# Steady step re-ordered on TensorE and VectorE in an image tokenizer with linear attention and routed experts

**Trace summary.** One profiled execution on the slowest core, in us unless ns is written; L12 is line 12 of the kernel. 1 busy time (PEld: TensorE's weight loads), 2 busy tenths in 40 slices (PEclk: granted clock), 3 DMA queues, 4 the chain that ended last, 5 costly groups with the idle time before them and its releaser, 6 DMA issues. The chain is left out here.

```text
span 472.2 us, 13300 instructions
## 1 busy us (share of the span) xinstructions
PE 427.0 (90%) x4174; PEld 331.8 (70%) x4175; DVE 267.7 (57%) x905; ACT 229.9 (49%) x562; POOL 292.1 (62%) x346
## 2 busy tenths in 40 slices
PE   3578899999999999998899999999999999999990
PEld 2455556666666665654446766778999999999990
DVE  1237999999999699999855551101333333333330
ACT  2445667777777477775453433243323332233320
POOL 4347656667676566676433667731777777776771
PEclk9668999999999799999779999999999999999996
DMA  8941002323333032111102329433787888888830
GB/s 299 351 142 55 20 11 76 103 78 103 103 82 101 18 98 74 52 30 52 52 16 55 107 83 297 129 87 80 233 263 239 275 249 264 252 259 246 262 102 0
DMA packets 48502, 63.76 MB, mean 135 GB/s; under 512 B 6278, under 2 KB 37512, under 8 KB 48322
## 3 DMA queue, kind: packets, MB, share of 16 engines
q1 hardware_dynamic: 43778, 54.32, 38.0%
q0 software_dynamic: 4384, 8.06, 5.5%
q10 hardware_dynamic: 288, 0.70, 0.4%
HBM read 49.11 MB, written 12.27 MB: 130 GB/s over the span
## 5 line engine op out<-in xcount | busy, mean ns | idle before, releaser
L664 POOL DMA_INDIRECT out<-work,token_buf x48 | 48.9, 1019 | 22.3 <-issue 19.8
L655 POOL DMA_INDIRECT work<-base_rows,token_buf x48 | 49.0, 1022 | 17.0 <-issue 13.5
L1532 DVE TENSOR_TENSOR work<-quad,const_sb 98x784 f32<-98x784 f32 (+1 forms) x48 | 50.5, 1052 | 7.6 <-PE quad L1083 7.4
L994 PE MATMUL bank<-x_sb,patch_w_sb 128*128 128x196 f32 x180 | 49.2, 375 | 6.1 <-DMA patch_w_sb<-in_patch_w 6.1
L1430 PE MATMUL quad<-w_sb,x_sb 128*128 x384 | 50.8, 275 | 0.0
L1413 PE MATMUL bank<-row_t,w_sb 128*128 128x128 f32 x384 | 50.8, 275 | 0.0
L607 POOL DMA_INDIRECT sorted_rows<-packed,slot_of x41 | 40.0, 976 | 16.0 <-issue 12.4
L1430 PEld LDWEIGHTS quad<-w_sb,x_sb 128*128 128x128 f32 x384 | 46.7, 192 | 0.2 <-issue 0.2
L1413 PEld LDWEIGHTS bank<-row_t,w_sb 128*128 128x128 f32 x384 | 46.7, 192 | 0.0
L952 ACT ACTIVATE row_t<-bank 128x128 f32<-128x128 f32 x48 | 13.3, 278 | 68.0 <-PE bank L1400 68.0
L1037 PE MATMUL bank<-qkv_w_sb,xin_t 128*128 128x384 f32 x96 | 43.6, 539 | 2.6 <-ACT xin_t L780 1.4
(11 more groups left out here) (154 smaller groups left out, 938.1 us busy)
## 6 DMA issues: line engine op xcount, KB each, us to landing
w_sb<-in_w SPq DMA_DIRECT2D x48, 512.0 KB
x_sb<-in_x SPq DMA_DIRECT2D x15, 588.0 KB, 4.3
token_buf<-sorted_rows SPq DMA_DIRECT2D x48, 66.0 KB
rows<-base_rows SPq DMA_DIRECT2D x10, 256.0 KB, 4.4
base_rows<-rows SPq DMA_DIRECT2D x10, 256.0 KB, 3.6
w_sb<-in_w SPq DMA_DIRECT2D x1, 2048.0 KB, 9.2
base_rows<-rows SPq DMA_DIRECT2D x16, 98.0 KB
base_rows<-rows SPq DMA_DIRECT2D x16, 64.0 KB
```

What stands on the lines that cost most here:

```text
L655: nc.gpsimd.indirect_dma_start(out=base_c[:, off % 4, :], out_offset=None, in_=base_rows, in_offset=bass.IndirectOffsetOnAxis(ap=id_of(off ...
L664: nc.gpsimd.indirect_dma_start(out=out_rows, out_offset=bass.IndirectOffsetOnAxis(ap=id_of(off), axis=0), in_=fin_c[:, off % 4, :], in_off ...
L994: mm = nc.tensor.matmul(patch_ps(i), patch_w_sb[:, k, :], x_sb[:, i % 3, k, :], start=(k == 0), stop=(k == KC - 1))
L1532: nc.vector.tensor_tensor(probs[0:w, t % 2, :, 0:w].rearrange("p (r e) n -> p r e n", e=2), score_ps(t), const("causal")[0:w, 0:w].unsquee ...
```

**Starting point.**

| | before |
|---|---|
| median of 3 runs | 479.81 us (472.6 to 480.39) |
| the profiled execution, its span | 474.09 us, 472.2 us |
| PE busy, share of the span | 427.0 us, 90% |
| DVE busy | 267.7 us, 57% |
| POOL busy | 292.1 us, 62% |
| ACT busy | 229.9 us, 49% |
| window 100 to 120 us: PE, DVE, ACT, POOL busy | 19.50, 18.80, 14.14, 12.80 us of 20 |

**Task.**

```python
h = tok(x)                      # patch products, four shifted copies, layer norm
h = concat([h, txt], axis=1)    # 16 x 324 x 128
X = layernorm(h)
q, k, v = xpos(X @ Wq), group_norm(xpos(X @ Wk)), X @ Wv      # 8 heads of 16
q = silu(q)
msr = einsum(q, k) * decay_matrix(S)                           # causal, 0.9 ** (n - m)
h = h + relu(einsum(msr, v) + X)
X = layernorm(h)
h = h + expert_of(top1(X @ gate_w.T))(X) + gelu(X @ sw1.T) @ sw2.T
```

**Patch.** Only the order of calls within the step of TensorE and of VectorE changes. On TensorE the first mix stands ahead of the token products; the third scores stand ahead of the turned rows; the second mix stands ahead of the first projection and the first turn-back; and the last patch product stands behind the first scores. On VectorE the third mask stands ahead of the sixth operation of `newton`. The orders of the last images are not touched.

```diff
             def step(n, at):
+                if at(4):
+                    mix(n - 4, 0)
                 if at(1):
                     tokens(n - 1)
                 if at(4):
-                    mix(n - 4, 0)
+                    scores(n - 4, 2)
                 if at(2):
                     turn_xin(n - 2)
                 if at(4):
-                    scores(n - 4, 2)
                     mix_input(n - 4, 1)
+                    mix(n - 4, 1)
                 if at(2):
                     qkv(n - 2, 0)
                 if at(4):
                     turn_back(n - 4, 0)
-                    mix(n - 4, 1)
                 if at(0):
                     patches(n, 0)
...
                 if at(5):
                     turn_normed(n - 5)
+                if at(3):
+                    scores(n - 3, 0)
                 if at(0):
                     patches(n, 5)
-                if at(3):
-                    scores(n - 3, 0)
                 if at(5):
                     gates(n - 5)
...
                     newton(n - 2, 4, 5)
                 if at(1):
                     rotate(n - 1, 0)
-                if at(2):
-                    newton(n - 2, 5, 6)
                 if at(3):
                     mask(n - 3, 2)
                 if at(2):
-                    newton(n - 2, 6, 8)
+                    newton(n - 2, 5, 8)
                 if at(1):
                     rotate(n - 1, 1)
```

**Outcome.** Slower: a run takes 3.5% more time than it did.

The changed kernel takes 491.27 us (490.69 to 491.79), the kernel before, measured beside it, 476.63 us: a ratio of 1.0354, with a 95% interval of 1.0283 to 1.0425. It is slower.

What follows compares the result with a forecast made beforehand. The prediction took a loop of waits through TensorE, VectorE and ScalarE to set the steady step. Its terms, +0.59 +0.91 -0.60 = +0.90 us, times 12 gave +10.8 us on 479.81: 490 us, range 475 to 499 us.

Steps and rivals of the forecast that it cites:

- +0.59 +0.91 -0.60 = +0.90 us a step: Sum for one steady step: later patch product, earlier second mix, third mask's saving; times 12 it is +10.8 us.
- loop of waits: In the twelve steady steps, waits through TensorE, VectorE and ScalarE set the step's 13.03 us, not one engine's load.
- the third mask ahead of the last square, -0.60 us: VectorE's key root: the last square, 0.78 us, should miss GpSimd's gain multiply behind the third mask, saving 0.60 us a step.
- The late patch product behind the first scores, +0.59 us: TensorE: behind eight score products the last patch product delays grid copy, border copies and ScalarE's later work by 0.59 us.
- only meet the later grid: TensorE's later token products: said to meet only the already later grid, so given no term in the sum.
- The second mix ahead of the first projection, +0.91 us: TensorE: the mix delays projection and first turn-back, so VectorE's first residual, first rotation and the rest come 0.91 us later.

**Why the total came near and its terms did not.**

The forecast was 490 us; 491.27 us were measured, 14.64 us more than the 476.63 us of the kernel before. The direction and the size came out, but not by the sum that was given, +0.59 +0.91 -0.60 = +0.90 us a step; the step, from one masked state (an operation of VectorE, L1653 in the kernel before) to the next, grew by 1.47 us, from 13.03 to 14.50 us. Places in a step are counted from the masked state below.

**The main cause.** TensorE's new order alone makes the loss: with VectorE's order put back the step stays at 14.50 us (one run). It does so in two ways. First, the fifth of the eight small operations of VectorE's key root falls behind the start of GpSimd's key gain multiply and is held until that ends: 0.87 us instead of 0.18, in front of the first rotation, the third mask and all that follows. In all five kernels in which it is caught the next masked state comes 5.68 to 5.70 us behind the end of that multiply, whatever else was put back, so the multiply's end sets the step. The forecast's loop of waits ran through TensorE, VectorE and ScalarE and left GpSimd out. With this operation put ahead of the first residual, and nothing of TensorE's order touched, it takes 0.18 us, the step falls to 13.71 us and the time to 481.87 us: 0.79 of the 1.47 us. (Some 0.1 us of it is the operation's own time, which moves into a wait.)

Second, the last patch product behind the first scores and the token products behind the first mix make the grid, the token products and the input norm late. With these two put back as well the first residual comes at 7.20 us instead of 7.71, the step still ends 6.00 us behind it, and so is 13.20 us: another 0.51 us. The time is 474.20 us, equal to the kernel before within the measurement (ratio 1.0024, 0.9981 to 1.0066). The shares depend on the order of undoing: with the patch and token products put back first, they give 0.61 us (14.50 to 13.89) and the fifth operation 0.69. What is left, 0.17 us, belongs to the second mix, the third scores, the third mask and the new place of the fifth operation together; it wasn't divided further.

**The step that failed: the third mask ahead of the last square, -0.60 us.** The forecast was that the key root's last square would miss GpSimd's gain multiply behind the mask. It did, 0.17 us instead of 0.78, but the multiply caught the fifth operation instead, since the late turn-back brought it there. With VectorE's old order on TensorE's new one the step is the same 14.50 us, so the term was 0, not -0.60. Even on the kernel before, where the fifth operation isn't caught in a steady step, moving the mask alone took the step only from 13.03 to 12.95 us: the freed time ends in a wait for TensorE's third turn-back. The mistake was to treat the long record as a cost of that instruction. It was a stretch of time, set by GpSimd, in which another operation of the key root was held just as well.

**The late patch product behind the first scores, +0.59 us.** Its direction was right: the border copies ended 0.89 us later in the step (3.61 against 2.72 us) and the input norm began 0.74 us later (3.64 against 2.90). But the term isn't one of the patch product by itself. Put back alone it returned the input norm to 2.90 us and left the step at 14.54 us, because the token products stayed late behind the first mix. These set the end of the multiply, and with it the end of the hold. The forecast dismissed the token products' new place ("only meet the later grid"); patch and token products back together gave 13.89 us.

**The second mix ahead of the first projection, +0.91 us.** Not a term of its own. It does make the first residual late, by 0.58 us against the run with the mix put back (7.71 and 7.13 us); with it back, the projection still waits for its input copy. But put back alone it left 14.49 us, and put back with the operation already free it gained 0.07 us (13.71 to 13.64), as TensorE's second projection then came too late instead. The two delays were added as if they lay one behind the other; they meet at the same hold, and undoing one leaves the other. That doesn't make the mix harmless: with the patch and token products in their old places and the mix, the third scores and the third mask as changed, the residual was still late (7.20 us against 6.46) and the operation still caught, and the step was 13.89 us.

**The third scores ahead of the turned rows.** The forecast gave this move no term. In the run just named the turned rows begin 4.81 us behind the masked state, right behind the third scores, where they began at 4.22 us before, though the input norm they need is on time. So the third scores share in the late residual there. No run puts them back alone, so how the late residual divides between them and the second mix stays open.

So the sum had no term for the largest share, the 0.79 us of the held operation; two delays added up and a saving that did not come stood in its place. That 490 was so near is luck, and owed to the start of the sum as well: it set out from 479.81 us, and the kernel before measured 476.63 us beside the changed one, so the growth was 14.64 us, not the 10.8 us of the sum.

**What to carry to other kernels.**

When a small operation has a long record that ends together with another engine's instruction, take it as a held stretch of time, not as the price of that operation. Before re-ordering, ask which operation will stand in that stretch afterwards, what stands behind it, and what sets the stretch's end. When two parts of a change end in the same wait, undoing either alone can show nothing; undo them together, or take the shared wait away, before calling a part harmless.

**What the runs showed of the hardware.**

In these traces a small VectorE operation with two operands in SBUF, the fifth of the key root, was held to the end of a GpSimd multiply that had started ahead of it, and the hold was recorded as the operation's own time, not as idle time. The ends agree within 0.05 us in the changed kernel (127.03 and 126.98), with the last patch product put back (127.21 and 127.17) and with the second mix put back (126.63 and 126.59). An operation that started first was not held: in the kernel before, the fifth operation began at 116.36, GpSimd's token multiply at 116.37, and it took 0.18 us. The first rotation, which reads PSUM and one operand in SBUF, took 0.41 us beside the multiply. The Trainium skill says as much on its page "SBUF — State Buffer", under "Who interferes with whom": a VectorE instruction with two inputs in SBUF contends with a GpSimd instruction that reads SBUF, and "Issue order, not op shape, decides who blocks." The traces agree with it in each of these numbers.

Not expected was that a held operation wasn't let in between two GpSimd multiplies that follow each other at once. It happened in a single step of the kernel before, too, as its timeline shows:

```profile
63.39 0.64 POOL L520 TENSOR_TENSOR tok_scaled<-tok_norm,par_sb 98x256 f32<-98x256 f32 x1 [1.11 <-ACT tok_norm L814]
...
63.47 1.42 DVE L1493 SCALAR_TENSOR_TENSOR guess<-square,guess 128x24 f32<-128x24 f32 x1
...
63.98 0.86 POOL L559 TENSOR_TENSOR k_cent<-k_cent,par_sb 128x384 f32<-128x384 f32 x1
```

The first multiply ends at 64.03, the operation at 64.89, with the second (64.84); that step took 13.78 us, the next one 13.02. Held through both multiplies, the same operation took 1.27 us with the patch product put back and 1.44 us with the second mix put back. That is why starting it earlier gained nothing in these two kernels.
